# A gated graph network on one core: the fifth weight product in slot 1, ranks 8 to 10 turned by DMA transfer, and late row normalization ahead of the low half

## The edit

1. The fold of layer 4 leaves the stretch ahead of slot 0. It goes into slot 1, into bank `P_T`, between `z_state` and `r_aggregate`, and ScalarE takes it out after `r_gate(1)`. `aggregate(0)` now follows fold 2 and stands ahead of fold 3. ScalarE takes the folds in the order 2, 3, 1, 4, with fold 2 between `raw_high(1)` and `aggregate_high(0)`. The wait for fold 4 ahead of the first matmul of slot 0 goes.
2. Ranks 8, 9 and 10 are turned by DMA transfer (slots 60, 63, 66) and no longer by TensorE (slots 62, 64, 66). Ranks 5 to 7 stay. The batches of the normalization become ranks 5 to 8 and 9 to 10; their chains run in slots 68 to 71 and 73 to 76.
3. POOL's 24 late normalizations run in slots 72 to 79 (3, 3, 3, 3, 4, 4, 2, 2) and no longer in 71 to 79 (3, 3, 3, 3, 3, 3, 3, 2, 1). From slot 70 they stand right behind `keep_part`, ahead of `state_low`, `join_up` and `residual`.

```diff
@@ -98,7 +98,7 @@
     ADJACENCY = {9: 5, 10: 6, 11: 7, 14: 8, 15: 9, 16: 10, 27: 11, 28: 12, 31: 13, 33: 14, 34: 15}
 
 
-    TAKEN = [4, 3, 2, 1]
+    TAKEN = [2, 3, 1, 4]
     FOLD_HIGH = {2: 1, 7: 2, 9: 3, 11: 4}
     FOLD_LOW = {3: 1, 8: 2, 10: 3, 12: 4}
 
@@ -109,33 +109,33 @@
 
 
 
-    SPLIT_UP = {24: 0, 27: 1, 30: 2, 33: 3, 36: 4, 51: 5, 54: 6, 57: 7}
-    BY_TRANSFER = 8
-    TURN = {62: 8, 64: 9, 66: 10}
+    SPLIT_UP = {24: 0, 27: 1, 30: 2, 33: 3, 36: 4, 51: 5, 54: 6, 57: 7, 60: 8, 63: 9, 66: 10}
+    BY_TRANSFER = 11
     TURN_EARLY = {77: 11, 78: 12, 79: 13}
-    UNSCALE = {63: (8, (0, 1, 2, 3)), 65: (9, (0, 1, 2, 3)), 67: (10, (0, 1, 2, 3))}
+    UNSCALE = {}
     for _slot, _rank in SPLIT_UP.items():
-        UNSCALE[_slot + 4] = (_rank, (0, 1))
-        UNSCALE[_slot + 5] = (_rank, (2, 3))
+        _wait = 4 if _rank < 10 else 3
+        UNSCALE[_slot + _wait] = (_rank, (0, 1))
+        UNSCALE[_slot + _wait + 1] = (_rank, (2, 3))
     UNSCALE_LATE = {77: 11, 78: 12, 79: 13}
-    RESIDUAL = {30: 0, 33: 1, 36: 2, 39: 3, 42: 4, 57: 5, 60: 6, 63: 7, 64: 8, 66: 9, 68: 10, 78: 11, 79: 12, 80: 13}
-    STATS = {31: 0, 34: 1, 37: 2, 40: 3, 43: 4, 58: 5, 61: 6, 64: 7, 65: 8, 67: 9, 69: 10}
-
-
-    NORM_BATCHES = [(0, 5), (5, 8), (8, 11), (11, 14), (14, 16)]
+    RESIDUAL = {_slot + (6 if _rank < 10 else 5): _rank for _slot, _rank in SPLIT_UP.items()} | {78: 11, 79: 12, 80: 13}
+    STATS = {_slot + (7 if _rank < 10 else 6): _rank for _slot, _rank in SPLIT_UP.items()}
+
+
+    NORM_BATCHES = [(0, 5), (5, 9), (9, 11), (11, 14), (14, 16)]
     NORM_BATCH_OF = [b for b, (r0, r1) in enumerate(NORM_BATCHES) for _ in range(r0, r1)]
     CHAIN = {44: (0, (), (0, 1), ()), 45: (0, (), (2, 3), ()), 46: (0, (), (4, 5), ()), 47: (0, (), (6, 7), ()),
              48: (0, (), (8, 9), ()), 49: (0, (), (10, 11), ()),
-             65: (1, (), (0, 1), ()), 66: (1, (), (2, 3), ()), 67: (1, (), (4, 5), ()), 68: (1, (), (6, 7), ()),
-             69: (1, (), (8, 9), ()), 70: (1, (), (10, 11), ()),
-             71: (2, (), (0, 1), (2,)), 72: (2, (), (3, 4), (5,)), 73: (2, (), (6, 7), (8,)), 74: (2, (), (9, 10), (11,))}
+             68: (1, (), (0, 1), (2,)), 69: (1, (), (3, 4), (5,)), 70: (1, (), (6, 7), (8,)), 71: (1, (), (9, 10), (11,)),
+             73: (2, (), (0, 1), (2,)), 74: (2, (), (3, 4), (5,)), 75: (2, (), (6, 7), (8,)), 76: (2, (), (9, 10), (11,))}
     CHAIN_STAGES = 12
+
+    ROWS_FIRST = 70
 
     ROOTED = len(NORM_BATCHES) - 2
     ROOTED_STAGES = 8
     NORMALIZE = {}
-    _counts = {50: 3, 51: 3, 52: 3, 53: 1, 54: 3, 55: 1, 56: 3, 57: 1, 58: 2,
-               71: 3, 72: 3, 73: 3, 74: 3, 75: 3, 76: 3, 77: 3, 78: 2, 79: 1}
+    _counts = {50: 3, 51: 3, 52: 3, 53: 1, 54: 3, 55: 3, 56: 1, 57: 1, 58: 2, 72: 3, 73: 3, 74: 3, 75: 3, 76: 4, 77: 4, 78: 2, 79: 2}
     _next = 0
     for _slot, _count in _counts.items():
         NORMALIZE[_slot] = range(_next, _next + _count)
@@ -431,8 +431,6 @@
                     pe.wait_ge(s_hlo, done(s))
                     if s >= 1:
                         pe.wait_ge(s_rsig, done(s - 1))
-                    else:
-                        pe.wait_ge(s_taken, TAKEN.index(4) + 1)
                     three_pass(P_r, gate(whh_hi, GR), gate(whh_lo, GR), *h, True, False)
 
                 def n_state():
@@ -476,6 +474,9 @@
                         aggregate(s)
                     n_state()
                     z_state()
+                    if s == 1:
+                        pe.wait_ge(s_taken, TAKEN.index(1) + 1)
+                        fold(P_T, 4)
                     r_aggregate()
                     if s == RAMP - 1:
                         aggregate(s + 1)
@@ -497,8 +498,6 @@
                     else:
                         pe.wait_ge(s_peaks, SPREAD[s])
                     spread(P_T, SPREAD[s])
-                if s in TURN:
-                    turn(TURN[s])
 
             pe.wait_ge(s_eye_bf, 1)
             spread(P_hn, 0)
@@ -513,12 +512,10 @@
             spread(P_z, 1)
             fold(P_T, 1)
             fold(P_in[0], 2)
+            aggregate(0)
+            spread(P_agg[1], 2)
             pe.wait_ge(s_peaks, 2)
             fold(P_z, 3)
-            pe.wait_ge(s_wpeaks, 1)
-            fold(P_r, 4)
-            aggregate(0)
-            spread(P_agg[1], 2)
             pe.wait_ge(s_whh_lo, 1)
             pe.wait_ge(s_wpeaks, 1)
             pe.wait_ge(s_peaks, 2)
@@ -631,11 +628,10 @@
             act.wait_ge(s_omega, 1)
             nc.scalar.activation(whh_hi[:, :], whh_sb, ACT.Copy, scale=omega[:, :]).then_inc(s_whh_hi, 1)
             fold_high(P_in[1], 0)
-            fold_full(P_r, 4)
             raw_high(1)
+            fold_full(P_in[0], 2)
             aggregate_high(0)
             fold_full(P_z, 3)
-            fold_full(P_in[0], 2)
             raw_high(2)
             act.wait_ge(s_bias, 1)
             for s in range(STEPS):
@@ -649,6 +645,8 @@
                 if 3 <= s < STEPS - SPLIT:
                     state_high(s + SPLIT)
                 r_gate(s)
+                if s == 1:
+                    fold_full(P_T, 4)
                 if s == 2:
                     state_high(5)
                 if RAMP - 1 <= s < STEPS - 1:
@@ -1088,6 +1086,9 @@
             for s in range(END + 1):
                 if s >= 1 and s <= END - 1:
                     keep_part(s - 1)
+                if s >= ROWS_FIRST:
+                    for col in NORMALIZE.get(s, ()):
+                        normalize(col)
                 if s in (1, 2):
                     pool_start(s + 2)
                 if s == 2:
@@ -1106,8 +1107,9 @@
                     join_up(SPLIT_UP[s - 2])
                 if s in RESIDUAL:
                     residual(RESIDUAL[s])
-                for col in NORMALIZE.get(s, ()):
-                    normalize(col)
+                if s < ROWS_FIRST:
+                    for col in NORMALIZE.get(s, ()):
+                        normalize(col)
             keep_part(END - 1)
             residual(14)
             for rank in range(TAIL_RANK, TILES):
```

## The program it belongs to

```python
def reference(x, adj, nodemask, weight, w_ih, w_hh, b_ih, b_hh):
    A = (adj != 0)
    h = x                                        # [64, 128, 128]
    for l in range(5):
        m = einsum('bnd,de->bne', h, weight[l])
        agg = einsum('bij,bid->bjd', A, m)
        h = gru_cell(agg, h, w_ih, w_hh, b_ih, b_hh)
    y = x + h * nodemask[..., None]
    return layernorm(y, axis=-1, eps=1e-5)

def gru_cell(m, h, ...):
    r = sigmoid(i_r + h_r); z = sigmoid(i_z + h_z); n = tanh(i_n + r * h_n)
    return (1 - z) * n + z * h
```

## Baseline

| what | value |
|---|---|
| time, median of 3 runs | 383.23 us (382.38 to 383.92) |
| profiled execution, its own time | 384.9 us |
| its span, first to last instruction | 383.1 us |
| granted TensorE clock, mean | 0.985 of full |
| busy: TensorE / VectorE / ScalarE / POOL | 94% / 86% / 77% / 67% |
| chain that ended last: TensorE / VectorE / ScalarE / issue | 88% / 5% / 2% / 2% |
| busy from 120 to 180 us: TensorE / VectorE / POOL | 60.00 / 56.51 / 40.10 of 60 us |
| busy from 300 to 320 us: TensorE / VectorE / POOL | 20.00 / 17.88 / 13.21 of 20 us |
| one `split_down` / `join_down` on VectorE, 255 us on | 1288 / 1382 ns |
| one `split_up` on ScalarE / `join_up` on POOL, 255 us on | 628 / 773 ns |
| one normalization on POOL (128 x 128), 255 us on | 458 ns |

### Its profile

The page is one execution under the profiler, slowest core; times in us unless marked ns, Lnnn a source line. Parts: engine busy times, 40 slices in busy tenths (PEclk is TensorE's granted clock), DMA queues, the critical chain, the costliest instruction groups (busy, mean ns, idle before and its releaser), DMA issues.

```text
span 383.1 us, 6884 instructions
## 1 busy us (share of the span) xinstructions
PE 360.2 (94%) x2141; PEld 183.7 (48%) x2141; DVE 331.2 (86%) x650; ACT 296.2 (77%) x506; POOL 257.6 (67%) x279
## 2 busy tenths in 40 slices
PE   2989999999999999999999999999999999999950
PEld 1434555555555555455555555455555555554520
DVE  6798789989889999999988878999997899878885
ACT  3667777877788788889888887788878887777773
POOL 1678556655665566677666585888876667688673
PEclk9999999999999999999999999999999999999995
DMA  8557455555465656776534323475543333234304
GB/s 238 115 138 165 110 112 130 118 110 111 110 130 124 142 129 139 143 155 130 124 58 76 61 56 56 80 138 114 111 83 70 65 58 60 56 82 110 84 28 138
DMA packets 126644, 40.79 MB, mean 106 GB/s; under 512 B 93072, under 2 KB 126480, under 8 KB 126608
## 3 DMA queue, kind: packets, MB, share of 16 engines
q1 hardware_dynamic: 126080, 40.09, 49.4%
q10 hardware_dynamic: 528, 0.26, 0.2%
HBM read 13.34 MB, written 4.19 MB: 46 GB/s over the span
## 4 chain that ended last, share of the span: by engine, by line
PE 88%; DVE 5%; ACT 2%; issue 2%; DMA 1%; SPq 0%; DVEq 0%; ACTq 0%
PE P_r L381 9%; PE P_z L383 9%; PE P_z L382 9%; PE P_r L383 9%; PE P_r L382 9%; PE P_z L381 9%; PE P_agg L398 4%; PE P_agg L396 4%; PE P_in L381 4%; PE P_in L383 4%; PE P_in L382 4%; PE P_hn L381 4%; PE P_hn L383 4%; PE P_hn L382 4%; DMA wT_sb<-in_weightT 1%
## 5 line engine op out<-in xcount | busy, mean ns | idle before, releaser
L1025 POOL TENSOR_TENSOR e_sb<-z_sb,hT 128x512 f32<-128x512 f32 x80 | 101.9, 1274 | 91.6 <-ACT z_sb L537 91.4
L1033 POOL TENSOR_TENSOR h_parts<-hT,h_parts 128x512 f16<-128x512 f32 x78 | 92.4, 1184 | 21.1 <-ACT h_parts L567 18.5
L537 ACT ACTIVATE z_sb<-P_z,bias_rz,scale 128x512 f32<-128x512 f32 x80 | 62.3, 778 | 50.2 <-PE P_z L383 50.0
L711 DVE SCALAR_TENSOR_TENSOR t_sb<-P_hn,scale,r_sb 128x512 f32<-128x512 f32 x80 | 59.9, 748 | 31.2 <-ACT r_sb L546 30.9
L551 ACT ACTIVATE P_in<-P_in,columns_sb,scale 128x512 f32<-128x512 f32 x80 | 59.9, 748 | 13.6 <-DVE P_in L717 12.6
L546 ACT ACTIVATE r_sb<-P_r,bias_rz,scale 128x512 f32<-128x512 f32 x80 | 62.3, 779 | 4.6 <-issue 2.2
L696 DVE SCALAR_TENSOR_TENSOR P_in<-z_sb,P_in 128x512 f32<-128x512 f32 x80 | 55.3, 691 | 9.0 <-ACT P_in L551 8.4
L703 DVE SCALAR_TENSOR_TENSOR hT<-P_in,scale,e_sb 128x512 f32<-128x512 f32 x80 | 59.3, 741 | 0.1
L717 DVE TENSOR_TENSOR P_in<-P_in,t_sb 128x512 f32<-128x512 f32 x80 | 55.2, 691 | 0.4
L722 DVE TENSOR_TENSOR g_lo<-P_agg,g_hi 128x512 f16<-128x512 f32 x80 | 54.4, 681 | 0.0
L558 ACT CAST g_hi<-P_agg 128x512 f16<-128x512 f32 x80 | 46.3, 579 | 1.0 <-PE P_agg L398 1.0
(11 more groups left out here) (142 smaller groups left out, 730.1 us busy)
## 6 DMA issues: line engine op xcount, KB each, us to landing
adj_sb<-in_adj SPq DMA_DIRECT2D x16, 256.0 KB, 3.6
nodes<-in_x SPq DMA_DIRECT2D x16, 256.0 KB, 3.1
out_h<-nodes SPq DMA_DIRECT2D x15, 256.0 KB, 2.5
hT<-in_xT SPq DMA_DIRECT2D x12, 256.0 KB, 3.3
h_nodes<-h_parts SPq DMA_TRANSPOSE x79, 3.1
raw<-in_xT SPq DMA_DIRECT2D x4, 256.0 KB, 5.6
w_sb<-in_w_T SPq DMA_DIRECT2D x1, 384.0 KB, 3.6
wT_sb<-in_weightT SPq DMA_DIRECT2D x1, 320.0 KB, 5.2
```

Source lines behind the costliest of these rows:

```text
L537: nc.scalar.activation(z_sb[step % 2][:, :], P_z[:, :], ACT.Sigmoid, bias=column(bias_rz, 1), scale=scale_col(step, OUT)).then_inc(s_zsig, 1)
L711: nc.vector.scalar_tensor_tensor(out=t_sb[step % 2][:, :], in0=P_hn[:, :], scalar=scale_col(step, BHN), in1=r_sb[step % 2][:, :], op0=ALU. ...
L1025: nc.gpsimd.tensor_tensor(e_sb[step % 2][:, :], z_sb[step % 2][:, :], hT[TILE[step]][:, :], ALU.mult).then_inc(s_e, 1)
L1033: nc.gpsimd.tensor_tensor(lo(h_parts[buf(step)]), hT[TILE[step]][:, :], hi(h_parts[buf(step)]), ALU.subtract).then_inc(s_hlo, 1)
```

## Measured

The edit cost 1.2% of the run time.

| | before | after |
|---|---|---|
| time, median of 4 runs | 383.1 us (382.38 to 383.92) | 387.8 us (386.93 to 388.81) |
| ratio after / before | | 1.0116, 95% interval 1.0094 to 1.0139 |
| profiled execution, own time / span | 384.9 / 383.1 us | 387.37 / 385.6 us |

A forecast was written before the change was run, and what follows sets the result against it. TensorE was taken to set the time from about 37 us to the last slot. Transposes -1.3, start -0.6 and end +0.4 sum to -1.5 us, from 383.2 to 381.7 us, range 380.2 to 383.4 us.

The forecast's parts named there:

- three ranks less of transposes give 1.3 us: Middle, TensorE's path: three ranks' transposes leave, 0.44 us each, so -1.3 us.
- The added VectorE work costs nothing: VectorE gets 2.7 us more a rank; from 120 to 180 us the same pattern never made TensorE wait, so nothing lost.
- The low half may come 1.8 us later: Ahead of the end: the low half comes up to 1.8 us later (4 x 458 ns), which the transfers have room for.
- The fold in slot 1 gives 0.6 us net: Start: without fold 4, copies come about 1.1 us earlier; in slot 1 it delays gates about 0.5 us; net -0.6 us.
- The end costs 0.4 us for one more row in slot 79: End, POOL on the path: a second normalization ahead of `z*h` of slot 79 adds 0.4 us.
- The rival that the prediction named: Slots 66 to 72: added VectorE work makes TensorE wait some 0.5 us a slot; about 385.5 us; slower by over 0.5%: 0.11.

## Review

### Why the prediction was wrong

**The main cause.** The change cost 4.4 us (3.6 to 5.3) because VectorE's small normalization operations (128 x 8 and 128 x 16 elements, 0.15 to 0.2 us each where nothing holds them) were held until POOL's multiplication `z*h` (1.27 us) ended: five of them took 1.15 to 1.24 us, in slots 72, 74, 75, 76 and 77. They stand ahead of the candidate (`n` of the GRU) and the new state for which TensorE waits, and slots 72 to 78 took 36.70 us in place of 31.41. It took two parts of the change together:

| slots 72 to 78, us | no operation held for 1 us in slot 72 | one held for 1 us in slot 72 |
|---|---|---|
| POOL's old order | 31.41 (the kernel before) and 31.36 | 33.05 and 34.24 (two kernels) |
| POOL's new order | 31.20, 31.21 and 31.33 (three kernels) | 36.70 (the changed kernel) |

The transfers and the regrouped batches made the first hold: rank 10's residual now ran on POOL as slot 72 began, `z*h` followed it without a gap, and two chain operations of ranks 5 to 8 stood beside both (0.43 and 1.19 us). The new order on POOL kept it going. With the rows behind `z*h`, the multiplication starts as soon as `z` is there, and not behind three normalizations. A late VectorE puts its chain operations right into it, is held for another microsecond, and hands the delay on through ScalarE's tanh and reset gate to its own next slot: from one `t_sb`, the first of VectorE's operations that waits for the reset gate, to the next it was 5.37 us (343.00 to 348.37), and not 4.33. With only those two operations of ranks 5 to 8 moved behind the new state, and everything else as changed, the kernel took 382.3 us in place of 387.8.

The Trainium skill, page "SBUF — State Buffer", section "Who interferes with whom", says that VectorE with two inputs in SBUF, or in a mode that uses two ports, shares ports with GpSimd, and that whichever comes second blocks until the other's instruction is over. The traces agree: `gap_square`, one of the small operations, with both inputs in SBUF, took 1.20 us when it started 0.09 us behind `z*h` and 0.17 us when it started 0.10 us ahead, while the candidate and `g_lo`, with one input in PSUM, took 0.68 to 0.70 us beside POOL's work.

The kernel before had this hold too, beside a TensorE that was busy throughout (60.00 of 60 us from 120 to 180 us). All 16 of VectorE's copies for the transfers started inside a `z*h` and ended 0.27 to 0.33 us behind its end, so that copies of one shape took from 0.51 to 1.52 us.

**TensorE bounds the middle, and three ranks less of transposes give 1.3 us: right.** Slots 60 to 71 took 51.98 us in place of 53.29.

**The added VectorE work costs nothing, since the same pattern ran beside a TensorE that never waited: the step that failed.** It held for slots 60 to 71, each 4.33 us. It did not look at what the transfers pushed back: the residual of rank 10, and chains of three operations a slot, now in slots 68 to 71 and 73 to 76. It put the holds at nothing, and they cost 5.29 us in slots 72 to 78. A busy share (56.5 of 60 us) told how much VectorE does, not what it meets. With the transfers and their batches and chains alone, without the new order and the new start, the kernel was 1.3 us slower than before, where the prediction had it 1.3 us faster.

**The low half may come 1.8 us later, the transfers have room: right, but the wrong question.** TensorE never waited for the transposed states in the changed kernel's trace from slot 0 on. What the new order moved onto VectorE's path was `z*h`, by bringing it earlier. This order alone, in the kernel before, cost nothing in slots 72 to 78 (31.21 us) and 0.7 us in all (0.1 to 1.5).

**The fold in slot 1 gives 0.6 us net, 1.1 us gained ahead and 0.5 us lost in slot 1: the net right, in part by luck.** Alone the moved fold gave 0.8 us (0.0 to 1.2), and the traces show 0.78 us less for slots 0 to 4. The 0.5 us charged for its return was too much: slot 1 had a wait that it filled, and took 5.55 us in place of 5.75. By these figures the gain ahead was some 0.8 us and not 1.1 us, so the two errors offset each other.

**The end costs 0.4 us for one more row in slot 79: size and reason missed.** It cost 0.86 us. With the same rows but POOL's old order the end took 19.85 us, as before; with the new order it took 20.27 us with one row in slot 79 and 20.72, 20.73 and 21.11 us with two. So it is the order: with two rows ahead of rank 12's residual, VectorE's statistics, which stand ahead of the last candidate (L715), waited for it, and the candidate started 5.34 us behind the start of slot 79 (364.88) and not 4.47 us (363.24). VectorE after, then the candidate before:

```profile
369.43 0.87 DVE L800 BATCH_NORM_STATS2 stats<-nodes 128x6 f32<-128x128 f32 x4 [0.77 <-POOL nodes L1065]
370.22 0.68 DVE L715 TENSOR_TENSOR P_in<-P_in,t_sb 128x512 f32<-128x512 f32 x1
```

```profile
367.71 0.68 DVE L717 TENSOR_TENSOR P_in<-P_in,t_sb 128x512 f32<-128x512 f32 x1
```

**The sum.** Predicted were -1.3 - 0.6 + 0.4 = -1.5 us. By the traces of the two kernels, from the start of slot 0 on, it was -1.31 - 0.78 + 0.86 + 5.29 = +4.06 us. The rival that the prediction named, packed chains that make VectorE late with some 2 us lost, had the place nearly right and the reason wrong: not the added work but the holds, and slower by over 0.5% was given a chance of 0.11.

### What to carry to other kernels

When work moves on POOL or VectorE, lay the two timelines side by side and look for small VectorE operations on SBUF that will stand inside a long POOL operation: each can cost what is left of that operation, whatever its own size (1.0 us for an operation of 0.2 us here), and 0.2 us of shift decided it. Put such operations where a late VectorE hurts nobody, or where a wait for POOL's result already stands ahead of them and no other long POOL operation follows. The new place needs the same look: with all the late chain operations behind the new state, two of them met POOL's low half and a residual, and one slot took 6.13 us in place of 4.33. A busy share says nothing about this, and a delay that ScalarE handed back to VectorE came again in four slots here.

### What else the runs showed of the hardware

The start varies from one execution to the next by more than the fold's gain. The first fold started between 6.15 and 7.49 us in the eight traces, after the weights had landed. Slot 0 began at 12.99, 14.15 and 14.75 us in the three with five folds ahead of it, and between 12.86 and 14.93 us in the five with four. The folds of layers 3 and 4 started 1.28 us apart in the kernel before (11.64 and 12.92), but 0.64 us apart in the kernel with only POOL's order changed, which is the same program up to there:

```profile
11.93 0.81 PE L426 MATMUL P_z<-w_sb,wT_sb 128*128 128x384 f32 x2
12.57 0.81 PE L426 MATMUL P_r<-w_sb,wT_sb 128*128 128x384 f32 x2
```

The granted clock was recorded as 1.00 in both executions from 6.5 us to slot 0, so it doesn't tell what set the pace; this stays open. A difference ahead of slot 0 between two single traces was therefore no measure of the change.
